# Self-attention with q and k projected transposed for two segments at a time, and a later final scaling

## The chip, the cores and the metric

The kernel runs on one core of a Trainium2 chip. The metric is the device time of one execution in microseconds (us), the median of several. The core has a matrix engine (TensorE, PE, with its weight loads as PEld), VectorE (DVE), ScalarE (ACT), GpSimd (POOL) and SyncE (SP), which here only issues DMAs. Each engine works through its own list in order and waits on semaphores. PE writes to PSUM, which has eight banks of 512 f32 columns on 128 partitions; DVE and ACT read it.

## The reference, cut to what matters

```python
def _L0_attn_ref(seq, g, w_qkv, w_out, pm):            # DIM 256, 16 heads of 64, segments of 128, 16 memory keys
    x = seq * rsqrt(mean(seq * seq, -1) + RMS_EPS) * g
    q, k, v = split(x @ w_qkv.T, 3)                    # each [4, 1024, 16 * 64], into heads
    q, k = _rope(q), _rope(k)                          # rotate pairs of channels by the token's angle
    # cut into 32 segments of 128 tokens; pm's 16 keys and values stand ahead of each
    scores = einsum('bhid,bhjd->bhij', q, k) * 64 ** -0.5
    scores = where(j - 16 <= i, scores, -1e30)         # causal inside a segment
    return einsum('bhij,bhjd->bhid', softmax(scores), v) ... @ w_out.T

x = layernorm(x + attn(x));  x = layernorm(x + cross_attn(x, ctx))
x = layernorm(x + ffn(x))                              # 8 experts, 2 a token, and one shared expert
```

The input is x of 4 x 1024 tokens by 256. Weights of the gain, the router and the experts are given.

## The kernel before

**Stages.** The kernel has two functions. `self_attention` goes through 32 segments of 128 tokens; four segments are a tile of 512 tokens, and two tiles are a batch. When a tile is through self-attention, its cross-attention, norms and router run mixed into the self-attention of the next. `experts` finishes the last tile's cross-attention, mixed with the shared expert of the first four tiles, then runs 39 blocks of 128 token-expert pairs per group of four tiles, and at the end the shared expert of the last four tiles (`up`, `hi`, `down`), mixed with gathering the experts' values (`gather`, `add`) and the final norm (`fs` statistics on DVE, `fr` root on POOL, `fn` scaling on ACT).

**The order** is written by hand: a string of steps for one segment, ORDER, and one for the opening, BEFORE. `segment_steps` turns them into steps, `mixed` lays another list between them, and each engine walks the one list and does its part of each step, so the string sets the order on all engines at once. Letters in capitals belong to the segment before, x to the one after the next, p, r and g to the next.

**Precision.** Projections use fp16 in two parts (a high part and the rest), three products each (PASSES). Scores, transposes and products with the probabilities are f32. In the trace an f32 matmul that isn't a transpose leaves two records.

**Steps of a segment.** x0, x1 (L1100) transpose the tokens; ACT (L1339) and DVE (L1218) split the result. p0 to p3 (L1110) project to q and k with tokens on the partitions, six matmuls of 512 columns for eight heads; the sum of squares (L1323) and its root scale the rope angles (g, L1199), and DVE rotates in three operations (L1230, L1232, L1233), POOL adds (L1044). r0 to r3 (L1116) transpose the rotated q and k back, four heads' pairs each, and ACT copies them (L1353, L1349). p4, p5 are v (L1344). s0 to s3 are the scores of four heads each: a mask of zeros and -1e30 through a bf16 identity (L1128, two banks), then four matmuls on 64 partitions each (L1132); DVE takes the minimum of negated scores (L1238), ACT the exponential with its sum (L1361). n (L1246, L1053) normalises, t (L1139) transposes the probabilities, m those of the memory, a (L1153, L1162) multiplies with the values, y (L1171) projects out.

**Banks.** All PSUM steps of the attention take their banks in turn from a ring of eight (`Ring`, USES says how many a step takes). A step waits until the use eight places before has been drained.

## Time and profile before

| | |
|---|---|
| median of 3 runs | 1522.08 us (1519.71 to 1523.20) |
| the profiled execution | 1529.66 us, its span 1527.60 us |
| PE busy | 1393.8 us, 91% of the span |
| weight loads | 992.4 us, 65% |
| ACT, DVE, POOL busy | 830.9 us, 827.7 us, 667.5 us |
| mean granted clock of PE | 0.959 |

Busy time is the union of an engine's instructions. Matmuls are pipelined, so their records overlap, and what a matmul costs in a queue is the distance from its start to the next start. An engine's idle time costs only where the engine that bounds the stage waits for it. The attention stage lasts to about 1060 us, the routed experts to about 1443 us, and the shared expert with the final norms to the end.

### The profile page before, as it was taken

Reading aid. Unit: us, or ns where it says so; the run is one execution under the profiler, and the core shown is the slowest. Engines: PE = TensorE matmul, PEld = TensorE weight load, DVE = VectorE, ACT = ScalarE, POOL = GpSimd, SP = SyncE. Lnnn points to the kernel's source line nnn. Section 1 sums busy time; section 2 is a strip of 40 time slices with the busy share of each in tenths; the row PEclk is TensorE's granted clock in tenths of the full one; section 3 lists DMA queues with packets and bytes.
Section 4 is the critical chain, followed back from the end, with each engine's and each line's share of the span. In section 5 each row is a group of like instructions: output and inputs, shape, how many; then the busy total and the mean of one; then the engine's idle time right before and its main releaser. Section 6 shows DMA issues by size and latency. Waiting matters only on the chain. (4 is left out here: it accounts for less than half of the span.)

```text
span 1527.6 us, 30199 instructions
## 1 busy us (share of the span) xinstructions
PE 1393.8 (91%) x10360; PEld 992.4 (65%) x10360; DVE 827.7 (54%) x2103; ACT 830.9 (54%) x2365; POOL 667.5 (44%) x744
## 2 busy tenths in 40 slices
PE   3899999999999999989989999998988899999965
PEld 1566677677767667755766776685566677776633
DVE  4555564665655566475635657543543544555354
ACT  4566665765566666645646656654534344445422
POOL 2455564554464455445435545432641350431172
PEclk9999999999999999979998999999999999999987
DMA  7081101101300210110011002004752452453241
GB/s 209 1 274 46 42 22 54 35 22 42 101 21 21 69 42 22 54 37 22 21 54 35 21 32 74 12 1 135 247 173 67 151 182 83 138 159 111 90 128 55
DMA packets 100639, 118.59 MB, mean 78 GB/s; under 512 B 17942, under 2 KB 88899, under 8 KB 100496
## 3 DMA queue, kind: packets, MB, share of 16 engines
q1 hardware_dynamic: 80480, 75.80, 15.7%
q10 hardware_dynamic: 13872, 24.09, 4.8%
q0 software_dynamic: 6144, 16.79, 3.5%
q8 instruction: 91, 1.49, 0.4%
q14 instruction: 52, 0.43, 0.1%
HBM read 64.61 MB, written 52.04 MB: 76 GB/s over the span
## 5 line engine op out<-in xcount | busy, mean ns | idle before, releaser
L1110 PE MATMUL ps_work<-w_qkv_split,x_transposed_split 128*128 128x512 f16 x1152 | 287.7, 391 | 14.9 <-DVE x_transposed_split L1218 8.9
L1361 ACT ACTIVATE probs<-ps_work,score_bias 128x144 f32<-128x144 f32 x512 | 187.8, 380 | 148.9 <-DVE score_bias L1238 148.9
L1044 POOL TENSOR_TENSOR roped<-rot_cos,rot_sin 128x512 f32<-128x512 f32 x128 | 165.7, 1295 | 143.5 <-DVE rot_sin L1233 143.4
L1053 POOL TENSOR_TENSOR probs<-probs,sum_reciprocal 128x512 f32<-128x512 f32 x128 | 137.7, 1076 | 139.0 <-DVE sum_reciprocal L1246 138.9
L1110 PEld LDWEIGHTS ps_work<-w_qkv_split,x_transposed_split 128*128 128x128 f16 x1152 | 110.3, 100 | 134.8 <-issue 34.9
L1230 DVE TENSOR_TENSOR rot_cos<-ps_work,rope_scaled 128x512 f32<-128x512 f32 x128 | 87.7, 685 | 84.9 <-PE ps_work L1110 72.0
L1238 DVE TENSOR_REDUCE score_bias<-ps_work 128x2 f32<-128x288 f32 x256 | 104.4, 449 | 52.9 <-PE ps_work L1132 52.1
L1542 POOL DMA_INDIRECT x_scores<-values_by_expert,pair_place x64 | 63.7, 996 | 144.9 <-DMA values_by_expert<-pairs_out 98.1
L1646 DVE SCALAR_TENSOR_TENSOR silu_gate<-ps_m,silu_gate 128x352 f32<-128x352 f32 (+2 forms) x102 | 57.3, 562 | 117.2 <-PE ps_m L1610 71.7
L541 POOL TENSOR_TENSOR x_scores<-x_scores,x_max 128x1232 f32<-128x1232 f32 x32 | 72.0, 2249 | 99.5 <-DVE x_max L726 99.4
L1361 ACT ACTIVATION_READ_ACCUMULATOR probs<-ps_work,score_bias 128x1 f32 x512 | 104.7, 204 | 0.0
L1371 ACT COPY probs_transposed<-ps_work 128x512 f32<-128x512 f32 x128 | 76.1, 595 | 45.0 <-PE ps_work L1139 42.3
L1629 PE MATMUL ps_m<-w_down_split,x_then_y 128*128 (+1 forms) x702 | 90.5, 274 | 9.8 <-DVE pairs_transposed_split L1679 9.1
L1132 PE MATMUL ps_work<-k_transposed,q_transposed 64*128 64x144 f32 x1024 | 98.8, 312 | 0.0
L1171 PE MATMUL ps_work<-w_out_split,ads_out_transposed_split 128*128 128x256 f16 x768 | 97.3, 278 | 0.0
L1171 PEld LDWEIGHTS ps_work<-w_out_split,ads_out_transposed_split 128*128 128x128 f16 x768 | 76.5, 100 | 24.6 <-issue 4.5
L1610 PE MATMUL ps_m<-w_gate_split,pairs_transposed_split 128*128 x468 | 85.6, 320 | 6.5 <-ACT pairs_out L1771 5.9
L1732 ACT ACTIVATE silu_gate<-ps_m 128x352 f32<-128x352 f32 (+2 forms) x102 | 50.3, 494 | 75.6 <-PE ps_m L1610 39.9
L1132 PEld LDWEIGHTS ps_work<-k_transposed,q_transposed 64*128 64x128 f32 x1024 | 71.0, 188 | 31.0 <-issue 31.0
L1529 POOL DMA_INDIRECT tokens_by_expert<-x_to_scatter,pair_place x64 | 63.5, 992 | 57.9 <-DVE tile_expert L822 31.1
L1067 POOL TENSOR_TENSOR expert_weights_split<-expert_weights,expert_weights_split 128x768 f16<-128x768 f32 x27 | 44.4, 1644 | 99.8 <-ACT expert_weights L1335 99.8
L1610 PE MATMUL ps_m<-w_up_split,pairs_transposed_split 128*128 x468 | 85.0, 319 | 1.4 <-DVE x_then_y L1688 1.4
(224 smaller groups left out, 2989.9 us busy)
## 6 DMA issues: line engine op xcount, KB each, us to landing
expert_split<-expert_weights_split ACTq DMA_DIRECT2D x27, 384.0 KB, 2.6
tokens_by_expert<-zero_rows SPq DMA_DIRECT2D x2, 4992.0 KB, 26.0
x_then_y<-tokens_by_expert SPq DMA_DIRECT2D x78, 128.0 KB
values_by_expert<-pairs_out SPq DMA_DIRECT2D x78, 128.0 KB
x_then_y<-in_x SPq DMA_DIRECT2D x8, 512.0 KB, 4.0
x_rows<-x_heads_then_x SPq DMA_DIRECT2D x8, 512.0 KB, 4.9
x_split_rows<-x_transposed_split SPq DMA_DIRECT2D x8, 512.0 KB, 2.8
acc<-x_rows SPq DMA_DIRECT2D x8, 512.0 KB, 5.3
```

The costliest lines, as they stand in the source:

```text
L541: pool.tensor_tensor(x, x, bcast(c.mx[:, t % 2, :].rearrange("p (g h) -> p g h", g=KD), 3, NCTX), ALU.subtract).then_inc(c.s_sub, 1)
L1044: pool.tensor_tensor(roped[:, k, :, :].rearrange("p h (s j) -> p s h j", s=2), rot_a[:, k % 2, :].rearrange("p (s h j) -> p s h j", s=2, h=8),
L1053: pool.tensor_tensor(prob[:, heads, 0:SEG], prob[:, heads, 0:SEG], bcast(rc[:, heads], 2, SEG), ALU.mult).then_inc(s_norm, 1)
L1110: ins = pe.matmul(at, xT[:, s % 2, zx, h, :], wqkv[:, zw, h, ch * 512:(ch + 1) * 512], start=(h == 0 and z == 0), stop=(h == KD - 1 and z ...
L1132: ins = pe.matmul(out[z][:, p * NK:(p + 1) * NK], qT[half, cur, 2 * k + p, :], kt[half, cur, 2 * k + p, :], start=False, stop=(p == 1))
L1171: ins = pe.matmul(at[:, 0:D], oT[:, zo, 4 * k + j, :], wo[:, zw, 4 * (j // 2) + 2 * k + j % 2, :], start=(j == 0 and z == 0), stop=(j == 3 ...
L1230: dve.tensor_tensor(rot_a[:, k % 2, :].rearrange("p (q j) -> p q j", q=16), at.rearrange("p (q j) -> p q j", q=16), bcast(cos, 1, 16), ALU ...
L1238: dve.tensor_reduce(nm[:, 4 * k:4 * k + 4].rearrange("p (h z) -> p z h", z=2)[:, z, :], c.slot(use + z)[:, 0:2 * NK].rearrange("p (h k) -> ...
L1361: ins = act.activation(prob[:, head, :], c.slot(use + z)[:, p * NK:(p + 1) * NK], ACT.Exp, bias=nm[:, head:head + 1], scale=-1.0, accum_ou ...
L1371: act.copy(pT[:, 4 * k:4 * k + 4, :], at.rearrange("p (h t) -> p h t", h=4)).then_inc(drained, 1)
L1610: ins = pe.matmul(ps_m[:, u % 4, 0:I], xq[:, q % 2, zx, k, :], w_e, start=(k == 0 and p == 0), stop=(k == KD - 1 and p == 2))
L1629: ins = pe.matmul(at[:, 0:D], hQ[0:m, q % 2, zh, n * P:(n + 1) * P], w_t, start=(n == 0 and p == 0), stop=(n == len(IT) - 1 and p == 2))
```

## The change

- q and k are projected with the stationary and the moving operand swapped (step q, L1129 of the new kernel): the weights are loaded, and the transposed tokens of two segments, 256 columns, stream through. The result has channels on the partitions, so the steps r are gone. One step gives 128 channels for both halves of the rotation (u = 0, 1); eight steps serve two segments.
- Since tokens are now the columns, the angles are a table by token (cos_sin_by_token), transposed in four steps c of the opening from rows loaded by eight DMAs into what will be the probabilities' tile. The root-mean-square scaling moves to the tokens themselves (step u, ACT, x_normed), ahead of their transposition.
- A head's 64 channels lie as two times 32. Scores are taken by eight heads at a time: four masks, then 16 matmuls on 32 partitions each, in four row groups and four banks; DVE and ACT do the second pair of banks in a step of their own, e. The normalised memory probabilities and the table of memory keys are laid out to match; the latter is loaded by 16 DMAs instead of 4.
- The order is a string for even segments and one for odd: four projections stand behind the first scores of every segment, the next tokens' transposition only in even ones.
- In the shared expert, two parts of the next tile's up products stand ahead of a down product; down goes through the hidden values part by part and waits for each part; the final norm's scaling (fn) comes four pieces later in the last loop.

```diff
@@ -45,40 +45,42 @@
-BEFORE = "w0 x0 x1 g w1 p0 w2 p1 w3 p2 r0 w4 p3 r1 w5 p4 r2 p5 r3 wo x0 x1".split()
-ORDER = "g0 T2 s0 p0 n0 p1 T3 M1 s1 p2 r0 n1 A0 s2 t0 r1 p3 Y0 n2 t1 m0 s3 r2 p4 Y1 x0 n3 p5 x1 r3".split()
+BEFORE = "c0 c1 c2 c3 u0 u1 w0 x0 x1 x2 x3 w1 q0 q1 w2 q2 w3 q3 w4 v0 w5 v1 wo".split()
+EVEN = "s0 q4 e0 q5 T2 M1 q6 T3 n0 q7 n1 A0 v0 s1 Y0 e1 t0 u0 Y1 t1 u1 v1 n2 m0 x0 x1 n3 x2 x3".split()
+ODD = "s0 q0 e0 q1 T2 M1 q2 T3 n0 q3 n1 A0 v0 s1 Y0 e1 t0 Y1 t1 v1 n2 m0 n3".split()
...
-    pieces = [[("up", tiles[0], 0)]]
+    pieces = [[("up", tiles[0], 0)], [("up", tiles[0], 1)]]
     for j in tiles:
-        pieces += [[("up", j, 1), ("hi", j, 0)], [("up", j, 2), ("hi", j, 1)],
-                   [("hi", j, 2)] + ([("split_rows", j + 2)] if j + 2 in tiles and j > 0 else [])]
-        pieces += ([[("up", j + 1, 0)]] if j != tiles[-1] else []) + [[("down", j, 0)], [("down", j, 1)]]
+        pieces += [[("up", j, 2), ("hi", j, 0)],
+                   [("hi", j, 1), ("hi", j, 2)] + ([("split_rows", j + 2)] if j + 2 in tiles and j > 0 else [])]
+        pieces += ([[("up", j + 1, 0)], [("up", j + 1, 1)]] if j != tiles[-1] else []) + [[("down", j, 0)], [("down", j, 1)]]
...
-            ready, norms = ready + norms[0:3], norms[3:]
+            ready, norms = ready + norms[0:2] + [[]] * LATE + norms[2:3], norms[3:]
...
+LATE = 4
-USES = {kind: 1 for kind in "x p r t m y ck cv cb tx cq cs ca cw to co t2 cr kp".split()}
-USES["a"] = USES["cs"] = USES["s"] = 2
+USES = {kind: 1 for kind in "c x q v t m y ck cv cb tx cq cs ca cw to co t2 cr kp".split()}
+USES["a"] = USES["cs"] = 2
+USES["s"] = 4
...
+            for u in range(2):
+                for r in range(4):
+                    sp.dma_start(rope[:, :, u, r, :], dram["rope"][0:TB * TT, u, :].rearrange("(n p) j -> p n j", p=P)).then_inc(s_angles, 16)
...
-                     *((kt[DH * z:DH * z + DH, r, :, SEG:NK], dram["mem_k"][DH * z:DH * z + DH, :, z, :])
-                       for r in range(2) for z in range(2))]
+                     *((kt[32 * e:32 * e + 32, r, u, :, SEG:NK],
+                        dram["mem_k"][DH * (e % 2) + 32 * u:DH * (e % 2) + 32 * u + 32, e // 2:H // 2:2, e % 2, :])
+                       for r in range(2) for u in range(2) for e in range(4))]
...
+                    first = (k % 2 * 2 + k // 4) * 512 + k // 2 % 2 * P
+                    for u in range(2):
+                        cols = slice(first + u * 256, first + u * 256 + P)
                         for h in range(KD):
-                            pe.wait_ge(*rw.done(USE["x", s, h]))
+                            for z, (zw, zx) in enumerate(PASSES):
+                                ins = pe.matmul(at[:, u * 256:(u + 1) * 256], wqkv[:, zw, h, cols], xT[:, r % 2, zx, h, :],
+                                                start=(u == 0 and h == 0 and z == 0), stop=(u == 1 and h == KD - 1 and z == 2))
...
-                    pe.wait_ge(s_roped, s * 4 + k + 2)
-                    for p in range(4):
-                        ins = pe.transpose(at[:, p * P:(p + 1) * P], roped[:, k, 2 * p:2 * p + 2, :], ident[:, :])
...
+                    pe.wait_ge(s_roped, s // 2 * 8 + 4 * k + 4)
+                    out = [c.slot(use + e) for e in range(4)]
+                    for e in range(4):
+                        pe.matmul(out[e][:, 0:2 * NK], identb[:, :], cmask[:, :, :], start=True, stop=False)
+                    for j in range(2):
+                        for u in range(2):
+                            for e in range(4):
+                                own = slice(32 * e, 32 * e + 32)
+                                ins = pe.matmul(out[e][:, j * NK:(j + 1) * NK], qT[own, cur, u, 2 * k + j, :],
+                                                kt[own, cur, u, 2 * k + j, :], start=False, stop=(j == 1 and u == 1))
+                                if j == 1 and u == 1:
+                                    ins.then_inc(rw.filled[(use + e) % c.slots], 1)
...
+                    cos, sin = angles[:, 0, own], angles[:, 1, own]
+                    t, a, b = (at_.rearrange("p (u t) -> p u t", u=2) for at_ in (at, rot_a[:, i % 2, :], rot_b[:, i % 2, :]))
+                    scale = (-SCALE, 1.0)[k % 2]
+                    dve.scalar_tensor_tensor(out=a, in0=t, scalar=scale, in1=bcast(cos, 1, 2), op0=ALU.mult, op1=ALU.mult)
+                    dve.scalar_tensor_tensor(out=b[:, 0], in0=t[:, 1], scalar=-scale, in1=sin, op0=ALU.mult, op1=ALU.mult)
+                    dve.scalar_tensor_tensor(out=b[:, 1], in0=t[:, 0], scalar=scale, in1=sin, op0=ALU.mult, op1=ALU.mult
+                                             ).then_inc(drained, 1)
...
+                if kind == "u":
+                    n = step[1]
+                    T, b = divmod(n, NB)
+                    act.wait_ge(s_rms, 2 * T + 2)
+                    if n >= 2:
+                        act.wait_ge(*rw.full(USE["x", n - 2, KD - 1]))
+                    act.activation(xs[:, n % 2, :], c.xy[:, T % 3, b, :], ACT.Copy, scale=rstd[:, n:n + 1]).then_inc(s_xs, 1)
...
-                    pe.wait_ge(s_hlo, LO["hi", j, len(IT) - 1] + 1)
                     pe.wait_ge(*rm.free(use))
-                    for t in (2 * u, 2 * u + 1):
-                        for n, (m0, m) in enumerate(IT):
+                    for n, (m0, m) in enumerate(IT):
+                        pe.wait_ge(s_hlo, LO["hi", j, n] + 1)
+                        for t in (2 * u, 2 * u + 1):
                             for p, (zh, zw) in enumerate(PASSES):
                                 ins = pe.matmul(at[:, (t % 2) * D:(t % 2 + 1) * D],
                                                 hS[0:m, n, zh, t * P:(t + 1) * P], c.shared[2][0:m, zw, n, :],
-                                                start=(n == 0 and p == 0), stop=(n == len(IT) - 1 and p == 2))
+                                                start=(n == 0 and t == 2 * u and p == 0),
+                                                stop=(n == len(IT) - 1 and t == 2 * u + 1 and p == 2))
                     ins.then_inc(filled, 1)
```

PE in a steady segment, without the cross-attention that is mixed in; L1128 and L1132 are the mask and the scores, L1110 projections, L1139 and L1143 transposed probabilities, L1116 transposed q and k, L1153 and L1162 the product with v. Before:

```order
L1128 MATMUL ps_work<-causal_mask,identity_bf 128x288 x2
L1132 MATMUL ps_work<-k_transposed,q_transposed 128x144 x4
L1110 MATMUL ps_work<-w_qkv_split,x_transposed_split 128x512 x12
L1139 MATMUL ps_work<-identity,probs 128x128 x4
L1143 MATMUL ps_work<-identity,mem_probs 128x128
L1128 MATMUL ps_work<-causal_mask,identity_bf 128x288 x2
L1132 MATMUL ps_work<-k_transposed,q_transposed 128x144 x4
L1110 MATMUL ps_work<-w_qkv_split,x_transposed_split 128x512 x6
L1116 MATMUL ps_work<-identity,roped 128x128 x4
L1153 MATMUL ps_work<-mem_probs_transposed,mem_v_blocks 128x128 x8
L1162 MATMUL ps_work<-probs_transposed,values 64x128 x16
```

After, the same place (L1149 mask, L1154 scores, L1129 projections of q and k, L1161 and L1165 probabilities, L1175 product with the memory's values):

```order
L1149 MATMUL ps_work<-causal_mask,identity_bf 128x288 x4
L1154 MATMUL ps_work<-k_rotated,q_rotated 128x144 x16
L1129 MATMUL ps_work<-x_transposed_split,w_qkv_split 128x256 x24
L1161 MATMUL ps_work<-identity,probs 128x128 x4
L1165 MATMUL ps_work<-identity,mem_probs 128x128
L1129 MATMUL ps_work<-x_transposed_split,w_qkv_split 128x256 x12
L1161 MATMUL ps_work<-identity,probs 128x128 x4
L1129 MATMUL ps_work<-x_transposed_split,w_qkv_split 128x256 x12
L1175 MATMUL ps_work<-mem_probs_transposed,mem_v_blocks 128x128 x8
```

The two score blocks of four heads became one of eight, the transposes of rotated q and k went, and four projections of 256 columns stand behind the block.

ACT at the end, around the first output scaling (out_tile); silu_gate and hidden_shared are a tile's hidden values, in three parts. Before:

```order
L1732 ACTIVATE silu_gate<-ps_m 128x512 x2
L1745 CAST hidden_shared<-silu_gate 128x512
L1732 ACTIVATE silu_gate<-ps_m 96x512
L1745 CAST hidden_shared<-silu_gate 128x512
L1745 CAST hidden_shared<-silu_gate 96x512
L354 ACTIVATE out_tile<-acc,ln_final_shift,ln_final_rstd 128x256 x4
L1732 ACTIVATE silu_gate<-ps_m 128x512 x2
```

After:

```order
L1755 ACTIVATE silu_gate<-ps_m 128x512 x2
L1755 ACTIVATE silu_gate<-ps_m 96x512
L1768 CAST hidden_shared<-silu_gate 128x512 x2
L1768 CAST hidden_shared<-silu_gate 96x512
L1755 ACTIVATE silu_gate<-ps_m 128x512 x2
L1755 ACTIVATE silu_gate<-ps_m 96x512
L1768 CAST hidden_shared<-silu_gate 128x512
L357 ACTIVATE out_tile<-acc,ln_final_shift,ln_final_rstd 128x256 x4
```

The scaling moved from ahead of the third tile's first hidden values to behind the first part's copy of that tile.

ACT in the opening, from the squares on (x_squared); w_qkv_split is a chunk of weights. Before:

```order
L1323 ACTIVATE x_squared,mean_square<-x_then_y 128x256 x4
L1311 ACTIVATE w_qkv_split<-x_probs_transposed,rms_gain_scaled 128x512 x2
L1339 ACTIVATE x_transposed_split<-ps_work 128x128 x2
L1311 ACTIVATE w_qkv_split<-x_probs_transposed,rms_gain_scaled 128x512 x2
L1311 ACTIVATE w_qkv_split<-x_heads_then_x,rms_gain_scaled 128x512 x2
L1311 ACTIVATE w_qkv_split<-x_then_y,rms_gain_scaled 128x512 x2
```

After:

```order
L1342 ACTIVATE x_squared,mean_square<-x_then_y 128x256 x4
L1362 ACTIVATE cos_sin_by_token<-ps_work 128x2x256 x4
L1370 ACTIVATE x_normed<-x_then_y,rms_reciprocal 128x256 x2
L1330 ACTIVATE w_qkv_split<-x_probs_transposed,rms_gain_scaled 128x512 x2
L1358 ACTIVATE x_transposed_split<-ps_work 128x128 x4
L1330 ACTIVATE w_qkv_split<-x_probs_transposed,rms_gain_scaled 128x512 x2
```

Four copies of the table and two scalings stand ahead of the first chunk.

## Rows read from the trace of the kernel before

**Rows 1.** Windows: busy us (instructions) of PE, PEld, DVE, ACT, POOL; granted clock; DMA share, GB/s.
```profile
100.00:1060.00 960.00, 914.42 (x7058) 654.69 (x7057) 545.19 (x1448) 581.19 (x1765) 468.79 (x515) 0.97 0.13 43
1060.00:1443.00 383.00, 352.35 (x2521) 261.02 (x2519) 187.59 (x437) 175.46 (x394) 118.84 (x130) 0.97 0.46 147
1443.00:1528.00 85.00, 55.89 (x293) 32.69 (x290) 42.89 (x104) 22.23 (x41) 41.54 (x48) 0.84 0.29 90
```

**Rows 2.** Waits of PE from 100 to 1060: total us, times, longest.
```profile
PE ps_work L1128 <- ACT k_transposed L1349: 8.3, 12, 1.8
...
PE ps_work L1128 <- ACT probs L1361: 3.9, 7, 1.0
```

**Rows 3.** Waits of PE from 1443 to 1528.
```profile
PE ps_m L1583 <- DVE hidden_shared L1660: 12.3, 4, 3.7
PE ps_m L1573 <- ACT silu_gate L1732: 5.2, 1, 5.2
```

**Rows 4.** Timeline of PE, 531 to 539: start, duration, instructions [idle before].
```profile
531.48 1.46 PE L1110 MATMUL ps_work<-w_qkv_split,x_transposed_split 128*128 128x512 f16 x6
532.78 1.47 PE L1171 MATMUL ps_work<-w_out_split,ads_out_transposed_split 128*128 128x256 f16 x12
534.09 0.27 PE L1100 MATMUL ps_work<-identity,x_then_y 128*128 128x128 f32 x1
...
535.60 0.60 PE L1116 MATMUL ps_work<-identity,roped 128*128 128x128 f32 x4
536.04 0.60 PE L1139 MATMUL ps_work<-identity,probs 128*128 128x128 f32 x4
537.80 0.41 PE L1128 MATMUL ps_work<-causal_mask,identity_bf 128*128 128x288 bf16 x2 [1.17 <-ACT k_transposed L1349]
538.14 0.76 PE L1132 MATMUL ps_work<-k_transposed,q_transposed 64*128 64x144 f32 x8
538.83 1.47 PE L1110 MATMUL ps_work<-w_qkv_split,x_transposed_split 128*128 128x512 f16 x6
```

**Rows 5.** Groups by line of ACT, DVE, POOL: busy us, mean ns, idle before.
```profile
L1361 ACT ACTIVATE probs<-ps_work,score_bias 128x144 f32<-128x144 f32 x512 | 187.8, 380 | 148.9 <-DVE score_bias L1238 148.9
L1361 ACT ACTIVATION_READ_ACCUMULATOR probs<-ps_work,score_bias 128x1 f32 x512 | 104.7, 204 | 0.0
...
L1349 ACT COPY k_transposed<-ps_work 128x512 f32<-128x512 f32 x64 | 38.6, 602 | 6.5 <-PE ps_work L1116 6.5
...
L1238 DVE TENSOR_REDUCE score_bias<-ps_work 128x2 f32<-128x288 f32 x256 | 104.4, 449 | 52.9 <-PE ps_work L1132 52.1
L1230 DVE TENSOR_TENSOR rot_cos<-ps_work,rope_scaled 128x512 f32<-128x512 f32 x128 | 87.7, 685 | 84.9 <-PE ps_work L1110 72.0 <-issue 12.8
...
L1044 POOL TENSOR_TENSOR roped<-rot_cos,rot_sin 128x512 f32<-128x512 f32 x128 | 165.7, 1295 | 143.5 <-DVE rot_sin L1233 143.4
```

**Rows 6.** Timeline of all engines, opening.
```profile
13.40 1.32 ACT L1311 ACTIVATE w_qkv_split<-x_probs_transposed,rms_gain_scaled 128x512 f16<-128x512 f32 x2
...
18.84 2.71 SPq L996 DMA_DIRECT2D k_transposed<-in_mem_k  x4
...
37.01 1.92 ACT L1315 ACTIVATE w_out_split<-x_scores 128x2048 f16<-128x2048 f32 x1
...
41.71 0.64 PE L1128 MATMUL ps_work<-causal_mask,identity_bf 128*128 128x288 bf16 x2 [5.13 <-issue]
```

**Rows 7.** DMA issues: KB each, median us to landing.
```profile
rope_tile<-in_rope SPq DMA_DIRECT2D x8, 192.0 KB, 4.2
```

**Rows 8.** Timeline of POOL and ACT, end of the run.
```profile
1446.43 1.08 POOL L1542 DMA_INDIRECT x_scores<-values_by_expert,pair_place  x1 [39.38 <-DMA values_by_expert<-pairs_out]
...
1480.68 0.22 POOL L341 TENSOR_SCALAR ln_final_rstd<-ln_final_mean_var 128x4 f32<-128x4 f32 x1
...
1482.67 2.07 ACT L354 ACTIVATE out_tile<-acc,ln_final_shift,ln_final_rstd 128x256 f32<-128x256 f32 x4 [9.75 <-POOL ln_final_shift L347]
...
1521.47 2.07 ACT L354 ACTIVATE out_tile<-acc,ln_final_shift,ln_final_rstd 128x256 f32<-128x256 f32 x4 [7.34 <-POOL ln_final_shift L347]
```

229 lines of the change are left out of this document (108 added, 121 removed).

## The prediction

> **What bounds the kernel now.** The shares of the page put TensorE first, far ahead of the others; the stretches say where that counts. From 100 to 1060 us, in the attention stage, PE is busy 914 of 960 us at a granted clock of 0.97, ACT 581, DVE 545, POOL 469; in the expert stage to 1443 us PE is again at 352 of 383; only in the last 85 us does it fall to 56 [rows 1]. Then PE's own waits: in 960 us the scores' mask waited 8.3 us for ACT's copy of transposed k and 3.9 us for a bank of exponentials [rows 2]; nothing there is large. So the attention stage is a queue of PE work with small gaps, and each microsecond that leaves that queue should leave the time, if the others keep up. The last 85 us are different: PE waits there 12.3 us for the hidden values of the down products and 5.2 us for a silu [rows 3].
>
> **Cadences.** PE records overlap, so I take start to next start from its timeline [rows 4]. Six fp16 matmuls of 512 columns: 531.48 to 532.78, 1.30 us. Twelve of 256 columns, each with its own weight load: 532.78 to 534.09, 1.31 us, so 0.109 each. Four f32 transposes: 535.60 to 536.04, 0.44 us. Two masks: 537.80 to 538.14, 0.34 us. Four score matmuls (eight records): 538.14 to 538.83, 0.69 us.
>
> What is inside the 0.69? A transpose is an f32 record of 128 columns and takes 0.11; a score record has 144 columns, so 0.12. Eight one after another would be 0.97 us, more than the 0.69 measured: the two row groups of 64 run side by side. Four rounds of two are 0.48; the other 0.21 is spent on entering and leaving.
>
> **The change, PE in the attention stage, for one of 32 segments.**
> - Transposes of rotated q and k (r0 to r3): removed, 4 x 0.44 = -1.76 us.
> - Projections of q and k: four steps of 6 x 512 columns (4 x 1.30 = 5.20) become four steps (eight for two segments) of 12 x 256 columns (4 x 1.31 = 5.24), +0.04. The columns are the same, the weight loads double, and the row of 12 shows that a load hides behind 256 columns.
> - Scores: four blocks of 2 masks and 4 matmuls, 4 x (0.34 + 0.69) = 4.12 us, become two blocks of 4 masks and 16 matmuls in four row groups of 32 partitions. Two more masks add 2 x 0.12 (288 bf16 columns at the per-column time of the fp16 matmuls, 1.30/6/512). If four row groups run side by side as two do, 16 matmuls are 8 rounds of 0.12, and with 0.21 of fixed time 1.17 us. Sum 2 x (0.58 + 1.17) = 3.50, -0.62.
>
> No row shows four row groups. Bounds: eight rounds without the fixed part, 0.96 a block, and all 32 records one by one, 32 x 0.12 = 3.8. I take 1.17, the nearest row being that of two groups. On four groups the Trainium skill has a measured case ("TensorE: Matmul & The Clock Gate", Part 3, packing small matmuls): 3.07 times the speed of one, not 4, with 512 columns. By that a block would be about 0.1 us longer and the whole kernel some 5 us slower than by my row; no run here shows it yet.
>
> Together -1.76 + 0.04 - 0.62 = -2.34 us a segment, x 32 = -75 us. The table of angles adds 16 transposes once, +1.8 us, which lies in the opening below.
>
> **Others in that stage.** ACT loses four copies of 0.60 [rows 5] a segment and gains one scaling of 128x256, which I price like the squares in the opening (about 0.4): -2.0 us. DVE loses one scaling of the angles and does the same three rotations on the same sizes. POOL's sum and normalisation stay. ACT was at 61%, and would be at about 58% of a shorter stage: no engine becomes a bound by its sum. What changes is who waits:
> - Score blocks now take four of eight banks. In an odd segment the next block needs the banks of the last one. ACT and DVE need 0.45 for the first minimum, then eight exponentials of 0.38 + 0.20 = 4.7, then the copy of t0, 0.6: 5.7 us. PE's own work between is Y0, t0, Y1, t1, v1, m0 = 2.62 + 0.88 + 1.30 + 0.11 = 4.9. So 0.8 short without the cross-attention steps that are mixed in between, 16 times: up to 13 us.
> - In an even segment the second block (s1) waits for the rotation of q7. DVE 0.69 and two of half the size (I take 0.4 each), POOL's sum 1.3 [rows 5] and a normalisation as long before it, 4.1 us; PE has A0 (24 matmuls at 0.11 or more) and v0, 3.9. 0.2 short, 16 times: 3 us.
> - The 8.3 us for k's copy go for good.
> I take +10 us for all of it; the bounds are -12 (the old waits gone, none new) and the third rival's.
>
> **The opening.** ACT splits the first weights at 13.40 us, and the first mask starts at 41.71, after the split of w_out at 37.01 [rows 6]. Now ACT first copies four tables (4 x 0.6) and scales two segments (0.9): +3.3 us before the first weights. Those copies wait for eight DMAs of 128 KB in pieces of 128 bytes; one rope tile of 192 KB in pieces of 384 took 4.2 us to land [rows 7]. On SP, 16 loads of k's memory instead of 4 (2.71 us for 4 [rows 6], so +8.1) stand ahead of w_out, which is split late (37.01), so its load has room. I take +6 us for all this, bounds +2 (much of the opening hides behind the split of the weights on DVE) and +25.
>
> **The end.** ACT's first output scaling started at 1482.67 after 9.75 us of idle, and the silu that PE waited for stood behind it; what it waited for was POOL's root, queued behind 26 gathers, from 1446.43 to 1480.68 [rows 8]. Now 28 gathers stand before that root, so it comes 2.5 us later, and the scaling ends near 1487. But PE has by then done all its work up to the third tile's down product, instead of the second's. From there: the rest of that product (about 4), one part of up (2.6), hidden values (2), the last product (5.5), so PE ends near 1503 instead of 1516. The outputs then queue: three scalings of 2.07, one after the other, each after the DMA of the one before (about 3), from about 1501 on; the last ends near 1514 instead of 1523.5 [rows 8]. So -10 us of the 13. Bounds: -4 and -14. The down product's waits part by part do the same for the last tile, and are in it.
>
> **The sum.** The profiled execution took 1529.66 us (span 1527.60 and 2.06 around it): 1529.7 - 75 + 10 + 6 - 10 = 1460.7. The median of the three runs is 7.6 lower, 1522.1, so 1453; with the clock grant as before. I forecast 1455 us.
>
> **Rivals.**
> 1. Four row groups don't run side by side, only two do. Then a block is 16 rounds, 1.92 + 0.21 = 2.13, and scores cost 2 x (0.58 + 2.13) = 5.42, +1.30 instead of -0.62. A segment gains 0.42, all 13 us: 1522 - 13 + 10 + 6 - 10 = 1515 us. For it: no row shows four. Against it: two run side by side without a loss.
> 2. PE is no longer the only bound: half of the attention gain is lost in short waits for ACT and DVE, spread over the stage. 1455 + 37 = 1492 us. For it: ACT waited 149 us in all for the minima [rows 5], so exponentials come in bursts. Against it: PE lost only 12 us to ACT at the masks.
> 3. Slower: each block of four banks finds the banks still full, since PE comes to it sooner and ACT empties them no faster. Eight exponentials are 4.7 us; if each of the two blocks waits 1.7 us, that is 3.4 a segment against a gain of 2.34, +1.06 x 32 = +34, with opening and end 1522 + 34 + 6 - 10 = 1552 us. It decides from 2.3 us of new waiting a segment. The granted clock fell to 0.5 in some stretches before (the mean of 0.97), and would do so more often. The Trainium skill warns of this ("TensorEngine Tiling (Array Packing)", Performance Considerations): tiling speeds TensorE but not the emptying of PSUM, which may become the bottleneck. The trace shows 3.9 us of it so far [rows 2]. Against: before, too, every bank was emptied by ACT at the same rate.
>
> **Chances.** Forecast 0.72 (own range 1438 to 1478), rival 1 0.10, rival 2 0.10, rival 3 0.08. The range that leaves out 2 in 10 cuts most of rival 1 and all of rival 3: 1436 to 1508. 0.2% (3 us) is about what can be told from no change here: faster by more 0.88 (forecast, rival 2, and rival 1 but for its upper end), within 0.03, slower 0.09.
>
> **What would show it.** In the profile after: score matmuls with 32 rows, a block's start to the next instruction 1.2 us (2.1 in rival 1, 3.8 one by one); a 12 x 256 projection 1.31 us; the stretch of the attention stage shorter by some 65 us at a PE share of at least 93%; waits of PE at the masks for probs below 15 us (50 or more in rival 3); the first mask between 44 and 50 us; ACT's first output scaling with the last down product already near. I am wrong if the cadence of 12 x 256 columns in the projections is above 0.12 us each, if PE's granted clock in the stage is below 0.93, or if the opening takes over 60 us to the first mask.

## The result and the profile after

The changed kernel takes 1538.1 us, the median of its first four runs, beside 1521.4 for the kernel before: a ratio of 1.0117, with a 95% interval of 1.0096 to 1.0139. It is 1.2% slower, where 1455 us were forecast, 83 us less. The profiled execution took 1535.55 us, its span 1533.7.

First the windows, whose stretches are cut as in [rows 1] and shifted to the later end (columns: stretch, length, busy us and instructions of PE, PEld, DVE, ACT, POOL, granted clock, DMA share, GB/s):

```profile
100.00:1060.00 960.00, 869.56 (x8342) 678.81 (x8340) 524.91 (x1426) 541.59 (x1726) 476.07 (x528) 0.96 0.11 36
1060.00:1450.00 390.00, 357.79 (x2599) 265.55 (x2598) 191.26 (x459) 178.55 (x401) 119.05 (x131) 0.98 0.46 146
1450.00:1534.00 84.00, 53.20 (x305) 30.44 (x302) 43.41 (x105) 22.77 (x43) 39.86 (x48) 0.88 0.30 93
```

In the attention stage PE is busy 870 of 960 us instead of 914. So work did go, 62 us of it over the whole kernel (PE's busy line on the page fell from 1393.8 to 1331.7 us), and the time did not. To say where it stayed, I split the span at two instructions that both kernels have, the start of the product of probabilities and values of the first and of the last segment:

| us | before | after |
|---|---|---|
| first score mask | 41.7 | 60.2 |
| start to segment 0's product | 69.4 | 94.0 |
| segment 0's product to segment 31's | 977.9 | 968.5 |
| segment 31's product to the end of the span | 480.4 | 471.2 |

The opening costs 24.7 us more, the attention stage 9.4 less (65 were forecast), the rest 9.2 less. The medians lie 17 us apart and these spans 6: the profiled execution of before was a long one of its kind, 1529.7, and that of after the shortest, 1535.55. So the two gains are not firm. Two kernels below, e_tail and b_wc13, have the attention steps of before but for one harmless place, and their stage took 970.7 and 966.5 us; beside these the change gained next to nothing there.

PE in that stage, before and then after (columns as above):

```profile
69.36:1047.23 977.87, 934.28 (x7254) 669.20 (x7252) 555.86 (x1470) 596.63 (x1826) 483.92 (x532) 0.97 0.14 47
94.01:1062.53 968.52, 878.08 (x8442) 685.36 (x8441) 528.53 (x1438) 544.66 (x1732) 479.85 (x534) 0.96 0.11 35
```

PE's busy time fell by 56 us, and its idle time, what is left of the stage, rose from 44 to 90 us.

**The new cadences.** The timeline of PE after, at three places of the stage (start, duration, instruction):

```profile
349.15 0.65 PE L1149 MATMUL ps_work<-causal_mask,identity_bf 128*128 128x288 bf16 x4
349.74 1.26 PE L1154 MATMUL ps_work<-k_rotated,q_rotated 32*128 32x144 f32 x32
350.93 1.48 PE L1193 MATMUL ps_work<-w_out_split,ads_out_transposed_split 128*128 128x256 f16 x12
...
431.84 1.26 PE L1154 MATMUL ps_work<-k_rotated,q_rotated 32*128 32x144 f32 x32
433.04 2.79 PE L1129 MATMUL ps_work<-x_transposed_split,w_qkv_split 128*128 128x256 f16 x24
435.67 0.60 PE L1161 MATMUL ps_work<-identity,probs 128*128 128x128 f32 x4
...
623.16 1.48 PE L1129 MATMUL ps_work<-x_transposed_split,w_qkv_split 128*128 128x256 f16 x12
624.48 2.48 PE L632 MATMUL ps_work<-ctx_v_blocks,x_probs_transposed 128*128 128x136 f32 x20
```

Four masks take 349.15 to 349.74, 0.59 us (0.58 forecast). Sixteen score matmuls in four row groups take 431.84 to 433.04, 1.20 us (1.17 forecast), and 1.19 at 349.74. Twelve projections of 256 columns take 1.31 to 1.32 us, as forecast from [rows 4].

**The waits.** PE from 100 to 1060 us, after (total us, times, longest), the rows that before has not or has smaller:

```profile
PE ps_work L612 <- ACT probs L1383: 7.3, 4, 2.2
...
PE ps_work L1161 <- ACT probs L1383: 5.4, 8, 1.4
PE ps_work L659 <- ACT x_heads_then_x L357: 4.7, 15, 2.4
PE ps_work L1109 <- ACT x_normed L1370: 4.5, 7, 1.6
PE ps_work L1193 <- ACT probs L1383: 4.4, 4, 1.6
...
PE ps_work L1149 <- DVE x_then_y L1279: 4.0, 3, 1.3
...
PE ps_work L1149 <- POOL k_rotated L1054: 3.6, 4, 1.1
...
PE ps_work L620 <- ACT probs L1383: 2.5, 1, 2.5
...
PE ps_work L1129 <- ACT probs L1383: 2.2, 3, 1.4
```

The wait for k's copy, 8.3 us, and that of the masks for exponentials, 3.9 [rows 2], are gone. In their place stand some thirty rows of small ones, at other instructions: cross-attention's scores (L612), the transposes of the probabilities (L1161), the output product (L1193). No row is above 8 us, and no engine is full: ACT is at 56% of the stage, DVE at 55%, POOL at 50%.

### The profile page after: what moved, and what is told of

It is laid out like the page before. It is cut to its first block and busy times, and to the rows that moved or that the text cites. A ratio compares the mean times of both kernels' runs of the same rounds, so it can differ in the third digit from the quotient of the medians.

```text
span 1533.7 us, 32743 instructions
## 1 busy us (share of the span) xinstructions
PE 1331.7 (87%) x11656; PEld 1011.3 (66%) x11656; DVE 798.1 (52%) x2071; ACT 777.9 (51%) x2273; POOL 661.7 (43%) x744
## 5 line engine op out<-in xcount | busy, mean ns | idle before, releaser
L1129 PE MATMUL ps_work<-x_transposed_split,w_qkv_split 128*128 128x256 f16 x1536 | 195.0, 282 | 6.4 <-DVE x_transposed_split L1233 4.3
L1061 POOL TENSOR_TENSOR probs<-probs,sum_reciprocal 128x512 f32<-128x512 f32 x128 | 133.3, 1041 | 113.5 <-DVE sum_reciprocal L1265 113.5
L1129 PEld LDWEIGHTS ps_work<-x_transposed_split,w_qkv_split 128*128 128x128 f16 x1536 | 152.3, 101 | 37.9 <-issue 10.7
L1054 POOL TENSOR_TENSOR q_rotated<-rot_cos,rot_sin 128x512 f32<-128x512 f32 x64 | 83.2, 1300 | 121.6 <-DVE rot_sin L1249 119.8
L1247 DVE SCALAR_TENSOR_TENSOR rot_cos<-ps_work,cos_sin_by_token 128x512 f32<-128x512 f32 x128 | 87.9, 687 | 85.9 <-PE ps_work L1129 85.2
L1138 PE MATMUL ps_work<-w_qkv_split,x_transposed_split 128*128 128x512 f16 x384 | 97.8, 392 | 11.6 <-DVE w_qkv_split L1221 11.6
L1193 PE MATMUL ps_work<-w_out_split,ads_out_transposed_split 128*128 128x256 f16 x768 | 95.4, 275 | 7.2 <-ACT probs L1383 4.4
L1054 POOL TENSOR_TENSOR k_rotated<-rot_cos,rot_sin 128x512 f32<-128x512 f32 x64 | 82.5, 1289 | 39.9 <-DVE rot_sin L1249 39.9
L1193 PEld LDWEIGHTS ps_work<-w_out_split,ads_out_transposed_split 128*128 128x128 f16 x768 | 72.6, 98 | 25.1 <-ACT probs L1383 6.9
L1154 PE MATMUL ps_work<-k_rotated,q_rotated 32*128 32x144 f32 x2048 | 87.4, 311 | 0.0
```

Source lines behind the costliest of these rows:

```text
L1054: pool.tensor_tensor(dst.rearrange("p b u t -> p u b t"), rot_a[:, at, :].rearrange("p (u b t) -> p u b t", u=2, b=2), rot_b[:, at, :].rea ...
L1061: pool.tensor_tensor(prob[:, heads, 0:SEG], prob[:, heads, 0:SEG], bcast(rc[:, heads], 2, SEG), ALU.mult).then_inc(s_norm, 1)
L1129: ins = pe.matmul(at[:, u * 256:(u + 1) * 256], wqkv[:, zw, h, cols], xT[:, r % 2, zx, h, :], start=(u == 0 and h == 0 and z == 0), stop=( ...
L1138: ins = pe.matmul(at, xT[:, s // 2 % 2, zx, h, own], wqkv[:, zw, h, (4 + k) * 512:(5 + k) * 512], start=(h == 0 and z == 0), stop=(h == KD ...
L1154: ins = pe.matmul(out[e][:, j * NK:(j + 1) * NK], qT[own, cur, u, 2 * k + j, :], kt[own, cur, u, 2 * k + j, :], start=False, stop=(j == 1 ...
L1193: ins = pe.matmul(at[:, 0:D], oT[:, zo, 4 * k + j, :], wo[:, zw, 4 * (j // 2) + 2 * k + j % 2, :], start=(j == 0 and z == 0), stop=(j == 3 ...
```

## Experiments

### The parts at the two ends

**e_tail**: the kernel before, with the changed `shared_steps`, `LATE = 4` and the down products part by part; nothing else.

> The kernel before, with the change's end alone (order of the shared expert's steps, final scaling four pieces later, down products part by part). From the traces, segment 31's values product to the end of the span took 480.4 us before and 471.2 us with the whole change. If that gain belongs to the end alone, this kernel is 9 us faster than before, about 1512 us. Rival: the two stages are not independent (the cross-attention steps and DMAs of the last tile reach into the end), and it gains under 4 us.

Measured: 1518.9 us, ratio to before 0.9997 (0.9979 to 1.0015): no change. From the first gather of the last eight tiles' combination [rows 8] to the end of the span took 81.2 us before, 79.0 here and 78.5 in the changed kernel. So the end's own gain is 2 to 3 us at most. The other 6.5 of the 9.2 lie ahead of that gather, and some 4 of them are scatter of the first profile: in the four other kernels below that keep before's end, that stretch took 79.5 to 80.2 us, and segment 31's product to the end of the span 474.5 to 475.6, not 480.4. The rival's number was right; its reason, that the stages reach into each other, was not tested.

**e_open**: the changed kernel with another opening.

```diff
-BEFORE = "c0 c1 c2 c3 u0 u1 w0 x0 x1 x2 x3 w1 q0 q1 w2 q2 w3 q3 w4 v0 w5 v1 wo".split()
+BEFORE = "u0 u1 w0 x0 x1 x2 x3 w1 c0 c1 c2 c3 q0 q1 w2 q2 w3 q3 w4 w5 v0 v1 wo".split()
-            for u in range(2):
-                for r in range(4):
-                    sp.dma_start(rope[:, :, u, r, :], dram["rope"][0:TB * TT, u, :].rearrange("(n p) j -> p n j", p=P)).then_inc(s_angles, 16)
+            sp.dma_start(rope_in[:, :, :, :], dram["rope"][0:TB * TT, :, :].rearrange("(n p) c j -> p n c j", p=P)).then_inc(s_angles, 16)
...
+                if step == ("c", 0, 0):
+                    pool.wait_ge(s_angles, 16)
+                    for u in range(2):
+                        ins = pool.tensor_copy(rope[:, :, u, :, :], bcast(rope_in[:, :, u, :], 2, 4))
```

> The changed kernel, with the opening alone mended: the rows of angles come in one DMA in pieces of 384 bytes instead of eight DMAs in pieces of 128, GpSimd spreads them over the four row groups, the first weights and inputs are split ahead of the tables of angles, and the splits of both weight chunks of v stand ahead of v's copies. If the opening cost the 18.5 us by which the first mask came later, the first mask comes at 42 to 46 us and the kernel is 15 to 18 us faster than the changed one: about 1521 us. Rival: the later start is made good or lost again in the attention stage, whose own chains set its length, and the gain is under 8 us.

The opening of the changed kernel, SP's queue and ACT:

```profile
2.12 0.44 SPq L985 DMA_DIRECT2D x_then_y<-in_x  x1
2.60 16.13 SPq L992 DMA_DIRECT2D probs_transposed<-in_rope  x8
...
22.41 0.60 ACT L1362 ACTIVATE cos_sin_by_token<-ps_work 128x512 f32<-128x512 f32 x1 [8.06 <-PE ps_work L1114]
...
26.27 1.32 ACT L1330 ACTIVATE w_qkv_split<-x_probs_transposed,rms_gain_scaled 128x512 f16<-128x512 f32 x2
...
49.16 0.60 ACT L1374 ACTIVATE values<-ps_work 128x512 f32<-128x512 f32 x1 [16.04 <-PE ps_work L1138]
49.66 1.32 ACT L1330 ACTIVATE w_qkv_split<-xq_transposed,rms_gain_scaled 128x512 f16<-128x512 f32 x2
```

and of e_open:

```profile
2.60 0.51 SPq L992 DMA_DIRECT2D probs<-in_rope  x1
...
16.05 1.32 ACT L1335 ACTIVATE w_qkv_split<-x_probs_transposed,rms_gain_scaled 128x512 f16<-128x512 f32 x2
...
24.71 1.36 ACT L1335 ACTIVATE w_qkv_split<-xq_transposed,rms_gain_scaled 128x512 f16<-128x512 f32 x2
```

Eight DMAs in pieces of 128 bytes held SP's queue for 16.13 us, ACT idled 8.06 us for the table and split the first weights at 26.27 instead of 13.40 [rows 6]; the last split of the projections' weights stood behind a copy of v that came at 49.16. In e_open they come at 16.05 and 24.71. The first mask is at 44.4 us (60.2), and the kernel takes 1525.3 us, 12.9 less than the changed one, ratio to before 1.0044 (1.0026 to 1.0061). That lies between the 15 to 18 us expected and the rival's 8. The form of the DMAs, the place of the tables and that of the last weights were changed together, so their shares are not known. At segment 0's product it is 17.2 us ahead; the attention stage gives 7 of these back (975.8 us). So the opening is part of the loss, and not most of the 83 us.

### Who sets the attention stage?

**b_pass2** and **a_pass2** leave one of three passes out of the projections of q and k, in the kernel before and in the changed one; **b_exp2** and **a_exp2** take one exponential for two heads, with one bias, one sum and a scale of 0.01, so what they compute is no longer the softmax. The edits in the changed kernel:

```diff
-                            for z, (zw, zx) in enumerate(PASSES):
+                            for z, (zw, zx) in enumerate(PASSES[0:2]):
```
```diff
-                        for j in range(2):
-                            own = 8 * k + 4 * (e // 2) + 2 * j + e % 2
-                            ins = act.activation(prob[:, own, :], c.slot(use + e)[:, j * NK:(j + 1) * NK], ACT.Exp,
-                                                 bias=nm[:, own:own + 1], scale=-1.0, accum_out=sums[:, own:own + 1])
+                        own = 8 * k + 4 * (e // 2) + e % 2
+                        ins = act.activation(prob[:, own:own + 3:2, :], c.slot(use + e)[:, 0:2 * NK].rearrange("p (h k) -> p h k", h=2), ACT.Exp,
+                                             bias=nm[:, own:own + 1], scale=-0.01, accum_out=sums[:, own:own + 1])
```

> The kernel before, with the third of three passes left out of the projections of q and k (2 x 512 columns less in each of four steps): TensorE has 4 x 0.43 = 1.73 us less to do in a segment, 55 us in all, and nothing else changes. Theory A (before, TensorE set the attention stage; with the change, chains through ScalarE and VectorE do): 40 to 55 us faster than before. Rival B (chains through the other engines set the stage in both kernels alike): under 20 us faster.

> The changed kernel, with the same pass left out (4 x 256 columns less in each of eight steps of a pair, again 1.75 us of TensorE in a segment, 56 us in all). Theory A: the removed work turns into waiting, under 20 us faster than the changed kernel. Rival C (TensorE still sets the stage, and its own pace or its clock lost the gain): 40 us or more faster.

> The kernel before, with one exponential of 288 columns for two heads instead of two of 144 (one bias and one sum for both, scale 0.01): ScalarE saves some 0.4 us a pair, 3.5 us a segment, 110 us in all, and empties each bank sooner. Theory A: under 15 us faster than before, since TensorE sets the stage. Rival B: 30 us or more faster.

> The changed kernel, with one exponential of 288 columns for two heads instead of two of 144, as above. Theory A: the waits for ScalarE's emptied banks and for the probabilities shrink, 30 to 50 us faster than the changed kernel. Rival C: under 12 us faster.

| | time, us | stage, us | stage, against its own kernel | PE, ACT busy on the page, us |
|---|---|---|---|---|
| before | 1522.8 | 977.9 | | 1393.8, 830.9 |
| b_pass2 | 1492.8 | 950.0 | -27.9 | 1340.0, 829.1 |
| b_exp2 | 1506.8 | 961.4 | -16.5 | 1380.2, 772.4 |
| after | 1538.1 | 968.5 | | 1331.7, 777.9 |
| a_pass2 | 1519.5 | 953.2 | -15.3 | 1291.3, 776.8 |
| a_exp2 | 1513.5 | 946.9 | -21.6 | 1323.6, 717.8 |

(The four cut kernels were timed once each, beside a run of before at 1522.8; the ten runs of e_tail lie up to 7 us from their median. The stages and busy times of before and after are those of the first profiles.)

A projection step without the third pass takes 0.87 us instead of 1.30, so about 55 us of TensorE's work left the stage in each of the pass2 kernels; the busy lines fell by 54 and 40 us. Of these 55 us the stage gave back 28 before, and only 17 to 21 if the 966.5 and 970.7 of the other two kernels with before's attention are taken; after the change it gave back 15. So TensorE was at most half the bound before, against what I had read from [rows 1], and the same or less after. ScalarE was no bound either. It saved less than the 3.5 us a segment (110 us in all) that I had estimated: its busy line fell by 58.5 and 60.1 us, for 16.5 and 21.6 us of the stage.

Theory A holds in part. After the change the kernel is more sensitive to ScalarE, 24.6 us of time against 16, though it wanted at least 30 and under 15. That the kernel before was more sensitive to TensorE, 30 us against 18.6 where it wanted 40, is within what single runs and the long first profile leave open. What stands is that in neither kernel did the removed work of one engine leave the time in full. A stage in which every engine's work counts in part may be one of chains from engine to engine, which hang on the order of the steps; the next experiments test that.

### The place of the expert weights' split

The steps of a segment are a list, and the list's positions fix where other work goes: `steps[:16] + [("wc", m)] + steps[16:]`. The change rewrote the list and left the 16. ACT's instructions at one place of the stage in e_open, with 16 (-) and with 13 (+):

```
-L1403 ACTIVATE heads_out_transposed_split<-ps_work 128x512 x2
-L1379 ACTIVATE values<-ps_work 128x512
-L1388 ACTIVATE probs,probs_sum<-ps_work,score_bias 128x144 x4
-L1358 ACTIVATE expert_weights_split<-expert_weights 128x768
-L1359 ACTIVATE expert_weights<-expert_weights 128x768
-L1388 ACTIVATE probs,probs_sum<-ps_work,score_bias 128x144 x4
+L1358 ACTIVATE expert_weights_split<-expert_weights 128x768
+L1359 ACTIVATE expert_weights<-expert_weights 128x768
+L1403 ACTIVATE heads_out_transposed_split<-ps_work 128x512 x2
+L1379 ACTIVATE values<-ps_work 128x512
+L1388 ACTIVATE probs,probs_sum<-ps_work,score_bias 128x144 x8
```

With 16 the two copies stand between the exponentials of the first and the second half of the second block in 18 of the 27 segments, and behind both halves in the other 9. In the kernel before, 16 put them behind 12 of the segment's 16 exponentials too, but there that is between two blocks and not inside one. With 13 they stand ahead of the second block's exponentials (before: of the last two blocks') in all 27. The timeline of the changed kernel shows what that does (last column: idle time before, and what ended it):

```profile
352.59 0.39 ACT L1383 ACTIVATE probs<-ps_work,score_bias 128x144 f32<-128x144 f32 x1
352.79 0.81 DVE L1257 TENSOR_REDUCE score_bias<-ps_work 128x2 f32<-128x288 f32 x2
...
353.41 0.88 ACT L1353 ACTIVATE expert_weights_split<-expert_weights 128x768 f16<-128x768 f32 x1
...
354.16 0.86 ACT L1354 ACTIVATE expert_weights<-expert_weights 128x768 f32<-128x768 f32 x1
354.89 0.61 ACT L867 COPY x_probs_transposed<-ps_work 128x512 f32<-128x512 f32 x1
...
355.36 0.42 ACT L1383 ACTIVATE probs<-ps_work,score_bias 128x144 f32<-128x144 f32 x1
...
357.11 0.79 PE L612 MATMUL ps_work<-ctx_k_blocks,xq_transposed 64*128 64x308 f32 x4 [1.85 <-ACT probs L1383]
```

The minima of the last two banks are there at 353.6; the exponentials that empty these banks start at 355.36, behind 1.5 us of weights and a copy for cross-attention. PE wants one of the eight banks for cross-attention's scores and waits 1.85 us. Over the stage ACT is busy 56% of the time.

**a_wc13** changes 16 to 13 in the changed kernel, **e_wc13** in e_open, **b_wc13** in the kernel before.

```diff
-            steps = [("wl", m)] + steps[:16] + [("wc", m)] + steps[16:]
+            steps = [("wl", m)] + steps[:13] + [("wc", m)] + steps[13:]
```

> The changed kernel with one number changed: in 27 of the 32 segments ScalarE's two copies and GpSimd's subtraction that split an expert weight (0.86 + 0.86 and 1.64 us) stand at place 13 of the segment's steps instead of place 16. The change made the steps of a segment different ones, and place 16, which was ahead of r1 or t0 before, fell behind or between the second block's eight exponentials, so the two copies hold up banks of scores and the copy of the next transposes. Theory D (a few such places in the order, not a sum of work on any engine, turned the removed work into waiting): 15 to 25 us faster than the changed kernel, 1513 to 1523. Rival E (the four-bank blocks themselves cause the waits): under 5 us.

> The kernel with the mended opening, and the same number 13 instead of 16. Theory D: the two gains add, 1525 - 20 = about 1505 us, faster than before by 15. Rival F (the gains are not independent; what the opening gave was lost again in the stage): 1515 or more.

> Control: the kernel before with the same number 13 instead of 16. There the place was a harmless one; the copies only move past t0 or the like. Theory D: within 5 us of before. If it gains 15 or more as well, the place of the copies was a defect of both kernels and says nothing on the change.

Measured: a_wc13 1513.3 us, 24.9 less than the changed kernel, ratio to before 0.9963 (0.9947 to 0.9978). e_wc13 1494.7 us, 30.6 less than e_open, 0.9851 (0.9832 to 0.9870). b_wc13 1515.4 us, 0.9992 (0.9972 to 1.0011). One number is worth 25 to 31 us with the change and nothing that can be told without it. (Kernels timed on different occasions are compared here, and before itself moved between 1518.0 and 1521.4; by the ratios it is 23 to 29 us.) The same step in e_wc13:

```profile
324.61 1.47 PE L1198 MATMUL ps_work<-w_out_split,ads_out_transposed_split 128*128 128x256 f16 x12
326.43 0.79 PE L612 MATMUL ps_work<-ctx_k_blocks,xq_transposed 64*128 64x308 f32 x4 [0.34 <-ACT probs L1388]
```

It waits 0.34 us. From e_open to e_wc13 PE's idle time in the stage fell from 93 to 67 us, and these waits of cross-attention's scores for exponentials from 7.2 to 0.7. Theory D stands, though e_wc13 came 10 us below the 1505 it gave; rivals E and F fall.

### The order of the other steps

**e_order** is e_open with other lists and places. To choose them I followed every wait through the program with the durations that the trace shows, and kept the moves that made the stage shorter.

```diff
-EVEN = "s0 q4 e0 q5 T2 M1 q6 T3 n0 q7 n1 A0 v0 s1 Y0 e1 t0 u0 Y1 t1 u1 v1 n2 m0 x0 x1 n3 x2 x3".split()
-ODD = "s0 q0 e0 q1 T2 M1 q2 T3 n0 q3 n1 A0 v0 s1 Y0 e1 t0 Y1 t1 v1 n2 m0 n3".split()
+EVEN = "s0 e0 q4 q5 M1 q6 n0 T2 T3 q7 A0 n1 v0 t0 u0 s1 e1 Y0 Y1 t1 u1 v1 x0 n2 m0 x1 x2 x3 n3".split()
+ODD = "s0 e0 q0 q1 T2 q2 M1 T3 q3 n0 n1 A0 s1 e1 Y0 Y1 v0 n2 m0 t0 t1 n3 v1".split()
...
-                steps = steps[:9] + [("ss", T + 1, 2 * b)] + steps[9:18] + [("ss", T + 1, 2 * b + 1)] + steps[18:]
+                steps = steps[:16] + [("ss", T + 1, 2 * b)] + steps[16:19] + [("ss", T + 1, 2 * b + 1)] + steps[19:]
...
-            steps = [("wl", m)] + steps[:16] + [("wc", m)] + steps[16:]
+            steps = [("wl", m)] + steps[:12] + [("wc", m)] + steps[12:]
```

**e_order_p2** leaves the third pass out of it as well. **b_order** is the kernel before with its list chosen in the same way: `ORDER = "g0 T2 s0 p0 M1 s1 n0 p1 T3 p2 A0 r0 n1 s2 p3 Y0 n2 r1 t0 r2 t1 m0 s3 p4 Y1 n3 x0 r3 p5 x1"`, the split at place 10, squares at 16 and 17.

> The changed kernel with the mended opening and other orders of the steps inside a segment, nothing else: s0 and e0 together, s1 and e1 together (a block's four banks are emptied without other work of ScalarE between), the projections q behind them, norms earlier or later by one or two places, the expert weight's split at place 12, the squares at 16 and 19. Same instructions, same banks, same counts. Walking the dependencies through with the durations of the trace gives 45 us less than with place 13 alone. Theory D (the order of the steps, not a sum of work, holds the stage): 1495 - 45 = about 1450 us, near what the prediction said of the change. Rival E (four-bank blocks cost what they cost in any order): 1480 or more.

> The same new order, with the third pass left out of the projections of q and k (1.75 us of TensorE in a segment, 56 us in all). With the change's own order this took 18.6 us off the time, with the order before 30. Theory D: with the waits gone, TensorE is nearer to being the bound, and at least 25 us come off, 1425 or less. Rival: ScalarE and VectorE have become the bound, and under 15 us come off.

> Control: the kernel before, its own projections and scores, with the order of its steps chosen in the same way (norms, masks and projections moved by a few places, the expert weight's split at place 10, squares at 16 and 17). By the same walk 35 to 40 us less than before. Theory D: about 1480 us, slower than the reordered changed kernel by 30 us, and that difference is what the change itself is worth. Rival G: the reordered kernel before is as fast as the reordered changed one, so transposing the projections is worth nothing.

| | time, us | ratio to before, 95% | stage, us |
|---|---|---|---|
| e_order | 1436.7 | 0.9461 (0.9432 to 0.9490) | 887.5 |
| e_order_p2 | 1410.6 | 0.9292 (0.9268 to 0.9316) | 861.9 |
| b_order | 1464.9 | 0.9644 (0.9618 to 0.9670) | 919.8 |

e_order has the changed kernel's instructions (its opening is e_open's) and is 5.4% faster than before, 6.6% faster than the changed kernel. The kernel before gains 3.6% by its order alone. Both came out faster than the 1450 and 1480 expected. The windows of the stage in e_order, then in b_order:

```profile
75.15:962.67 887.52, 853.74 (x8442) 676.31 (x8440) 526.55 (x1439) 542.45 (x1734) 478.64 (x533) 0.98 0.12 39
```
```profile
67.44:987.26 919.82, 906.33 (x7258) 655.11 (x7256) 546.12 (x1472) 599.16 (x1828) 481.35 (x533) 0.99 0.15 50
```

The difference between these two kernels, 28 us, is what the change, with its mended opening, is worth beside these two orders; that either is the best for its kernel was not shown. By the spans (1434.0 and 1462.9) it is 32.3 us in the stage and 4.3 behind it, less 7.8 up to segment 0's product. Rival G falls, and so does rival E. But PE is idle for 34 us in e_order's stage and for 13 in b_order's: of 53 us less PE work, 20 still turned into waiting. Whether that is the price of blocks of four banks or of an order that could be better is open. Even in e_order only 26 of 56 us of removed TensorE work leave the time: TensorE is not alone there either, which Theory D's wording ("nearer to being the bound") covers only just.

**e_se** and **e_ss** are e_wc13 with one thing more each: the two halves of each block together, or the squares at other places.

```diff
-EVEN = "s0 q4 e0 q5 T2 M1 q6 T3 n0 q7 n1 A0 v0 s1 Y0 e1 t0 u0 Y1 t1 u1 v1 n2 m0 x0 x1 n3 x2 x3".split()
-ODD = "s0 q0 e0 q1 T2 M1 q2 T3 n0 q3 n1 A0 v0 s1 Y0 e1 t0 Y1 t1 v1 n2 m0 n3".split()
+EVEN = "s0 e0 q4 q5 T2 M1 q6 T3 n0 q7 n1 A0 v0 s1 e1 Y0 t0 u0 Y1 t1 u1 v1 n2 m0 x0 x1 n3 x2 x3".split()
+ODD = "s0 e0 q0 q1 T2 M1 q2 T3 n0 q3 n1 A0 v0 s1 e1 Y0 t0 Y1 t1 v1 n2 m0 n3".split()
```
```diff
-                steps = steps[:9] + [("ss", T + 1, 2 * b)] + steps[9:18] + [("ss", T + 1, 2 * b + 1)] + steps[18:]
+                steps = steps[:16] + [("ss", T + 1, 2 * b)] + steps[16:19] + [("ss", T + 1, 2 * b + 1)] + steps[19:]
```

> The kernel with the mended opening and place 13, with one thing more: e0 stands right behind s0 and e1 right behind s1, so VectorE's minima and ScalarE's exponentials of a block's four banks are not cut in two by the projections' rotation (q4, q0) or by the product Y0. Theory D: part of what the whole new order gave (58 us over place 13), some 10 to 15 us: about 1482. Rival: adjacency gives nothing, since PE's own order is hardly touched by it; within 4 us of 1495.

> The kernel with the mended opening and place 13, with only ScalarE's two squares of the next tile moved from places 9 and 18 to 16 and 19 of a segment (16 of 32 segments have them, 0.43 us each). A sum of work knows no difference. Theory D (places count, not sums): about 8 to 10 us faster, 1486. Rival: such a short instruction hides anywhere; within 3 us of 1495.

Measured: 1479.3 us, ratio 0.9726 (0.9689 to 0.9763), and 1478.7 us, 0.9726 (0.9690 to 0.9761): each about 16 us faster than e_wc13, where 10 to 15 and 8 to 10 were expected. For the squares, ACT's waits show one reason. In e_wc13, and not in e_ss, ACT stands still for the load of the next tile's input:

```profile
ACT x_squared L1347 <- DMA x_then_y<-in_x: 4.8, 3, 3.4
```

That is 4.8 us of ACT's time, beside 16 gained. How the rest comes about is not split up. Of the 58 us between e_wc13 and e_order, these two account for some 31 if they add, which was not run; the other moves, of norms, masks, values and transposes, were made together and stay unsplit.

## Why the prediction was wrong, step by step

- **"Each microsecond that leaves that queue should leave the time, if the others keep up."** This step failed, and it was the base of the sum. A PE share of 95% in [rows 1] is not a stage bound by PE: b_pass2 took some 55 us out of it and the stage gave back 28 at most, and e_order_p2 gave back 26 of 56 against e_order, with far fewer waits. I had also looked at the waits of the masks alone [rows 2], 12 us; PE was idle for 44 us in that stage. The rest of the chain was hidden just behind PE.
- **-1.76 us of transposes, +0.04 of projections, -0.62 of scores.** Each cadence came as forecast: 1.31 to 1.32 us for 12 x 256 columns, 1.20 for a block of four row groups against my 1.17, 0.59 for four masks against 0.58. For four row groups the Trainium skill ("TensorE: Matmul & The Clock Gate", Part 3, packing small matmuls) would have had a block about 0.1 us above my 1.17; the trace shows 0.03, between the two. Rival 1 falls. The sum of -75 us did not show in full all the same: PE's busy time in the stage fell by 56. Ten more us at the half clock level (71 against 61) make about 5 of the other 19, by my estimate. More waits make a further part, since the record of a step runs on after the queue is free (1.46 us against 1.30 in [rows 4]) and so covers the start of each. The rest is not split up.
- **"I take +10 us for all of it"**, the new waits. This is the term that carries most of the miss: the stage became 9.4 us shorter instead of 65. Of these 56 us, 37 are idle time of PE beyond my 10 (44 to 90 us), and the other 19 are those of the busy time above. The wait for q7's rotation, which I had put at 3 us, came at 3.6 (L1149 for k_rotated); that of the masks for exponentials, put at up to 13, did not come. What came was elsewhere. I had worked the term out at two places, the block's banks in odd segments and q7's rotation in even ones, from PE's own steps, and wrote "without the cross-attention steps that are mixed in between". The place of the split of the expert weights (25 to 31 us, a_wc13 and e_wc13), of the squares (16, e_ss) and the halves of the blocks (16, e_se) were all to be read in the order of ACT's instructions, and I had not laid ACT's row beside PE's.
- **The opening, +6, bounds +2 to +25.** It was 18.5 us to the first mask and 24.7 to the first product, at the upper bound; the first mask at 60.2 us is also one of the signs of being wrong that I had named (over 60). I had priced the eight DMAs by one landing of 4.2 us [rows 7]; they held SP's queue for 16.13 us, and the tables stood first in ACT's order, ahead of all weights. Mended, the opening costs 2.7 us to the first mask (44.4 against 41.7), 7.4 to the first product.
- **The end, -10, bounds -4 to -14.** From the first gather it was -2.7, below the nearer bound. The times of the last part, after:

```profile
1455.23 1.08 POOL L1564 DMA_INDIRECT x_scores<-values_by_expert,pair_place  x1 [38.00 <-DMA values_by_expert<-pairs_out]
...
1494.47 2.08 ACT L357 ACTIVATE out_tile<-acc,ln_final_shift,ln_final_rstd 128x256 f32<-128x256 f32 x4 [1.93 <-POOL ln_final_shift L350]
...
1514.12 2.07 ACT L357 ACTIVATE out_tile<-acc,ln_final_shift,ln_final_rstd 128x256 f32<-128x256 f32 x4
1521.33 2.07 ACT L357 ACTIVATE out_tile<-acc,ln_final_shift,ln_final_rstd 128x256 f32<-128x256 f32 x4 [5.13 <-POOL ln_final_shift L350]
1527.53 2.07 ACT L357 ACTIVATE out_tile<-acc,ln_final_shift,ln_final_rstd 128x256 f32<-128x256 f32 x4 [4.13 <-POOL ln_final_shift L350]
```

The first scaling came 39.2 us behind the first gather, 3.0 later than before [rows 8], where I had 2.5. The last down product started 59.1 us behind it instead of 64.1, and its last matmul 62.9 instead of 69.6, so PE ends some 7 us earlier and not 13, and of that the last scaling keeps 2.7 (72.3 instead of 75.0). Two steps failed here: PE was to end 13 us earlier, and the scalings were to follow one another closely from there; the last two waited 5.13 and 4.13 us for POOL instead.

- **The rivals.** Rival 2 named the right mechanism, short waits for ACT and DVE spread over the stage, and let it take half of the 75 us; of these only 9.4 us were left in the stage, waits and the busy time that did not go taken together. Rival 3 had the right sign and the wrong place. It wanted each block to find its four banks full; but the mask's waits for exponentials went from 3.9 us to none that is listed, while other steps wait for banks that exponentials hold: 7.3, 5.4, 4.4, 2.5 us in the rows of waits, and 2.2 at the projections. The Trainium skill's warning that the emptying of PSUM may become the bottleneck ("TensorEngine Tiling (Array Packing)", Performance Considerations) bears on this: with the change's order it did, in part, and e_order shows that it need not.
- **Chances.** I gave a slower kernel 9% and this kind of wait a cost that could be worked out for two places. The waits were the least known term. Their upper bound, the third rival's, was wide enough, but my own range of 1438 to 1478 let all terms together be only some 20 us off.

## What to carry to other kernels

When a change rewrites the list of steps that all engines walk, look at everything that is placed by its number in that list, and print the rows of the emptying engines beside those of TensorE: what now stands between an accumulator's last write and its emptying. A high busy share does not say that removed work leaves the time; taking a known amount of work out of the kernel before (here one pass, some 55 us of it, for 28 at most) measures it. One profile is one execution: the stage of nearly the same steps took 966 to 978 us in three of them, so a gain of 10 us read from two profiles is not firm. A change of this kind and a new order belong together: as it came the change gave +1.2%, with another opening and order -5.4%, of which 3.6 points came to the kernel before by its order alone.
